# Four runs of constant matmuls put into TensorE's first waits of an eight-core normalise, project and gate kernel

## The chip, the cores and the metric

The kernel runs on the eight cores of one Trainium2 chip, with one launch. Each core runs the same program on its own inputs. The metric is the device time of the slowest core in microseconds, the median of three runs; lower is better.

## What is computed

`x` is (2, 2048, 2048) in float32. Cut to what matters:

```python
xn = layernorm(x, axis=-1)                       # eps 1e-5, no scale, no shift
q = transpose(xn, (2, 0, 1))                     # for every position l: 2 x c
prob = softmax(einsum('lnc,lmc->lnm', q, q) / sqrt(c))
s = xn + transpose(einsum('lnm,lmc->lnc', prob, q), (1, 2, 0))
base = einsum('bsd,od->bso', xn, W_base) + b_base            # 2048 x 2048 weights
weights = sparsemax(einsum('bsd,ed->bse', xn, W_router) + b_router)   # 8 experts
h = einsum('bsd,edr->bser', xn, lora_A)                      # rank 16
g = silu(base + einsum('bser,bse,ero->bso', h, weights, lora_B))
out = x + s * g
```

## The kernel before

The eight cores are four groups of channels by two halves of the positions. Each core reads all of `x` as 32 tiles of 128 rows by 2048 (`x_nat`), since the 2x2 scores of a position need the sums over all channels. Tiles 0 to 7 are the core's own tokens (1024 of them): these are normalised, turned by TensorE, split into two f16 halves (`yt_hi`, `yt_lo`) and multiplied with the weights. Tiles 8 to 31 only go into the scores. The output is 16 groups `f`, each 128 output features by 512 tokens; for each, `base` (L1314) issues 16 x 3 matmuls (hi by hi, lo by hi, hi by lo), `lora` (L1334) adds three more, ScalarE's `gate` (L671) takes the silu, and VectorE's `difference`, `half_s`, `times_gate` (L1003, L1008, L1017) and `add_x` of VectorE or GpSimd put the output together.

Each engine has its own list of steps, written out by hand: the order of the calls is the order of the work on that engine, and semaphores join them. SyncE's list (L316 to L433) issues all DMAs in one queue, each after the waits that its buffer needs.

The start is the part that the change touches. The names of its steps:

- VectorE: `stats(0..1)` (L847; the mean and variance of a tile are out at L858, with `s_mv`), `normalise(0)` (L891, L894), `tile_lo` (L909, L913; the low half of four turned blocks), `normalise(1)`, `scales` (L860; here for the LoRA and router weights, first instruction L865), `lora_b_scale`, `products(0)` (L986, L991 and L993), `block_scale(0)` (L906, first instruction L867), `aug_lo(0..3)` (L876, L880 and L882), `weights_lo(0, 0..1)` (L896, L903), `tile_lo(1, 1)`, `stats(2, 0)`, `block_scale(1)` (L867 again), `stats(2, 1)`, two `tile_lo`, `weights_lo(0, 2)` and `weights_lo(0, 3)`.
- ScalarE: `squares_aug(0)` (L575, L578), `tile_hi(0, 0..2)` (L644, L647), `squares_aug(1)` (L578, L581), `tile_hi(0, 3)`, `squares(0, 0)` (L589, L595), `tile_hi(1, 0)`, `aug_hi(0)`, `squares(0, 1)` (L595, L598), `aug_hi(1..3)`, `weights_hi(0, 0..1)` (L600, L607), `squares(1, 0..1)`.
- TensorE: `transposes(t, k)` (L1235, L1245) turns four 128x128 blocks of tile t into one of three `tp` banks; `total_aug` (L1271) and `total(b)` (L1279, L1284) add sums of squares over the partitions with matmuls of 1 or 3 columns, from which VectorE takes a power of two as a scale for the f16 split; `hidden(t)` (L1256) issues 16 pairs of matmuls, 272 columns (L1265) and 136 columns (L1267) of the augmented matrix, each quarter of them waiting for one `tile_lo` and one `aug_lo`; `base(0, 0, 4, half=0)` issues 12 matmuls of 256 columns and waits for `weights_lo(0, 0)`; `total(1)` comes after those 12.
- SyncE: the queue stands at `load_w(2, 0)` (L332) and then `load_w(2, 1)` (L333, issued at L282), which reuses the raw weight buffer and waits for `weights_lo(0, 1)` and then `weights_lo(0, 3)`. Behind it stand `load_b(1)`, `load_rest(4)`, `load_rest(5)`, `load_own(5)` and all later loads.

PSUM has eight banks: three `z`, three `tp`, `hb` (hidden and the totals) and `red`. The first use of `red` is `reduce(0)` (L1295), after `transposes(6, 0)`; it starts its sums afresh. `ones` is a 128x128 tile of 1.0 in float32, set by GpSimd at the start (`s_const`), and `ident` the identity.

Two later steps are spoken of: `reduce(r)` waits for GpSimd's `fold(r)` (L492, L497), and after `reduce(7)` and `dots` (L1305) VectorE computes `hp` (L982), which the output steps of all 16 groups need.

Of the kernel before, what the change touches and what calls it, by code (L numbers as in the profile page):

```python
# [15 lines left out]
def build(nc, x_nat, w_t, a_t, r_t, lora_b, bias_t, b_router, x_t, out_t):  # L16
# [4 lines left out]
    F32, F16, BF16, U32 = mybir.dt.float32, mybir.dt.float16, mybir.dt.bfloat16, mybir.dt.uint32  # L21
# [3 lines left out]

    TILES, P, L = x_nat.shape
    OB, _, KB, _ = w_t.shape
    PAIRS = TILES // 2
    C = PAIRS * P
# [29 lines left out]
    with ExitStack() as ctx:  # L59
        def sb(name, shape, dt=F32):  # L60
            return ctx.enter_context(nc.sbuf_tensor(name, shape, dt))

        def sem(name):
            return ctx.enter_context(nc.semaphore(name))

        def bank(name):
            return ctx.enter_context(nc.psum_tensor(name, [P, CH], F32))
# [20 lines left out]
        ones = sb("ones", [P, P])  # L88
# [49 lines left out]
        red = bank("red")  # L138
# [12 lines left out]
        s_mv = sem("s_mv")  # L151
# [46 lines left out]
        def chunks(t, size):  # L198

            return [part[:, c:c + size] for part in (own_cols(t), rest_cols(t)) for c in range(0, HL, size)]  # L200
# [3 lines left out]
        def tp_index(t, k):  # L204
            return NQ * t + k + len([m for m in MIX_AFTER if m <= t])
# [5 lines left out]
        def pieces(b):  # L211
            return 4 if b < 2 else 2

        def pieces_before(b):
            return sum(pieces(k) for k in range(b))
# [19 lines left out]
        def z_bank(f, half=None):  # L235

            return z[f % ZBANKS] if f < GROUPS - 1 or half != 1 else tp[(tp_index(OWN, 0) + 1) % TPBANKS]
# [994 lines left out]
        def _(pe):  # L1232
            mm = nc.tensor.matmul

            def transposes(t, k):  # L1235
                i = tp_index(t, k)
                piece = 1 if k < NQ // 2 else 2
                if t < DVE_NORMS:
                    pe.wait_ge(s_vnorm, 2 * t + piece)
                else:  # L1240
                    pe.wait_ge(s_norm, 2 * (t - DVE_NORMS) + piece)
                if i >= TPBANKS:
                    pe.wait_ge(s_lo, i - TPBANKS + 1)
                for a, chunk in enumerate(chunks(t, P)[4 * k:4 * k + 4]):
                    last = nc.tensor.transpose(tp[i % TPBANKS][:, a * P:(a + 1) * P], chunk, ident[:, :])  # L1245
                last.then_inc(s_tp, 1)
# [3 lines left out]
            def bank_read():  # L1250
                if hiddens:
                    pe.wait_ge(s_hraw, hiddens)
                if totals:
                    pe.wait_ge(s_scale, totals)

            def hidden(t):  # L1256

                nonlocal hiddens
                bank_read()
                hiddens += 1  # L1260
                for k in range(KB):
                    if k % 4 == 0:
                        pe.wait_ge(s_lo, tp_index(t, k // 4) + 1)
                        pe.wait_ge(s_alo, k // 4 + 1)
                    mm(hb[:, 0:2 * AUG], yt_hi[:, k, t * P:(t + 1) * P], a_hl[:, k, :, :].rearrange("p h r -> p (h r)"),  # L1265
                       start=(k == 0), stop=False)
                    last = mm(hb[:, 0:AUG], yt_lo[:, k, t * P:(t + 1) * P], a_hl[:, k, 0, :], start=False,  # L1267
                              stop=(k == KB - 1))
                last.then_inc(s_h, 1)

            def total_aug():  # L1271
                nonlocal totals
                pe.wait_ge(s_ssq, 3)
                totals += 1
                mm(sums[:, 0:1], ones[:, :], ssq[:, 0:1], start=True, stop=False)
                mm(sums[:, 0:1], ones[:, :], ssq[:, 1:2], start=False, stop=True)
                mm(sums[:, 1:2], ones[:, :], ssq[:, 2:3], start=True, stop=True).then_inc(s_sum, 1)

            def total(b):  # L1279
                nonlocal totals  # L1280
                pe.wait_ge(s_ssq, 3 + 3 * (b + 1))
                bank_read()
                totals += 1
                mm(sums[:, 2 + 3 * b:5 + 3 * b], ones[:, :], ssq[:, 3 + 3 * b:6 + 3 * b], start=True, stop=True)\  # L1284
                    .then_inc(s_sum, 1)
# [19 lines left out]
            def dots():  # L1305
# [5 lines left out]
                                               ident[:, :])  # L1311
                last.then_inc(s_dots, 1)

            def base(f, first=0, end=KB, half=None):  # L1314

                ob, tb = groups[f]
                w = ob % WRING
                tiles = range(TPB * tb, TPB * (tb + 1)) if half is None else range(TPB * tb + 2 * half, TPB * tb + 2 * half + 2)
                cols = slice(tiles[0] * P, (tiles[-1] + 1) * P)
                out = z_bank(f, half)[:, cols.start - tb * CH:cols.stop - tb * CH]  # L1320
                if first == 0 and f >= ZBANKS:
                    pe.wait_ge(s_g, f - ZBANKS + 1)
                for k in range(first, end):
                    if k % 4 == 0:
                        pe.wait_ge(s_lo, tp_index(tiles[-1], k // 4) + 1)
                    if k % (KB // pieces(ob)) == 0:
                        pe.wait_ge(s_wlo, pieces_before(ob) + pieces(ob) * k // KB + 1)
                    ks = slice(k * P, (k + 1) * P)

                    mm(out, w_hi[:, w, ks], yt_hi[:, k, cols], start=(k == 0 and (half != 1 or f == GROUPS - 1)), stop=False)  # L1330
                    mm(out, w_hi[:, w, ks], yt_lo[:, k, cols], start=False, stop=False)  # L1331
                    mm(out, w_lo[:, w, ks], yt_hi[:, k, cols], start=False, stop=False)  # L1332
# [10 lines left out]

            pe.wait_ge(s_const, CONST)
            pe.wait_ge(s_ident, 1)
            transposes(0, 0)
            transposes(0, 1)
            transposes(0, 2)
            transposes(0, 3)
            total_aug()  # L1350
            transposes(1, 0)
            transposes(1, 1)
            total(0)
            transposes(1, 2)
            transposes(1, 3)
            hidden(0)
            base(0, 0, 4, half=0)
            total(1)
            base(0, 4, 8, half=0)
            hidden(1)  # L1360
            base(0, 8, 16, half=0)
            base(1, 0, 4, half=0)
            transposes(2, 0)
# [148 lines left out]
```

## Time and profile before

| | us |
|---|---|
| median of 3 runs | 266.43 |
| the three runs | 266.98, 266.43, 265.96 |
| the profiled execution's own time | 266.96 |
| its span on the slowest core (core 7) | 265.1 |
| spans of the eight cores | 261.3, 264.2, 259.2, 263.5, 264.3, 261.6, 259.3, 265.1 |
| TensorE busy on core 7 | 235.1 (89%) |
| VectorE busy | 226.9 (86%) |
| ScalarE busy | 163.6 (62%) |
| GpSimd busy | 139.3 (53%) |
| read from HBM by core 7 | 47.78 MB |

All profile figures are of core 7 where no core is named. Times on the trace count from the first instruction of that core. The span is 1.9 us shorter than the profiled execution's own time, which includes what lies around the first and the last instruction. A matmul's busy time includes its way through the array, and the next one starts before it ends; the distance between two starts is what a matmul costs. In the lists of instructions, a bracket gives the idle time of the engine before the line and what ended it.

### The profile page before, as it was taken

What the parts mean: (1) busy time and instruction counts of PE and PEld (TensorE: products, weight loads), DVE (VectorE), ACT (ScalarE), POOL (GpSimd) and SP (SyncE); (2) the same over time, 40 slices, a digit from 0 to 9 for tenths busy, and PEclk for the clock granted to TensorE, in tenths of its full rate; (3) what the DMA queues carried; (4) which work ended last, traced back from release to release, by engine and by line L of the source; (5) the groups of instructions that cost most, each with busy time, mean ns of one, the idle gap of its engine ahead of it and who ended that gap; (6) DMA issues with size and microseconds to landing.
All of it is one profiled execution on the core that took longest, in us unless ns stands there. A gap on an engine that the chain in (4) does not pass through costs nothing.

```text
span 265.1 us, 4263 instructions; the slowest of 8 cores (259.2 to 265.1 us)
## 1 busy us (share of the span) xinstructions
PE 235.1 (89%) x1445; PEld 136.9 (52%) x1445; DVE 226.9 (86%) x388; ACT 163.6 (62%) x276; POOL 139.3 (53%) x227
## 2 busy tenths in 40 slices
PE   0056999999999999999979999989979999999992
PEld 0045789889975745444424444434414444444681
DVE  0779899899889979899996795999456999999996
ACT  1069778996976779889879996886362604110100
POOL 2240043259400674649286928689478629299440
PEclk9995699999999999999999999999997999999998
DMA  5999828999999999999988989993003052871463
GB/s 111 282 272 332 253 60 197 223 255 180 372 229 143 277 310 239 219 231 198 260 252 179 363 182 215 244 302 151 0 0 119 2 152 85 232 244 41 132 226 121
DMA packets 17302, 52.26 MB, mean 197 GB/s; under 512 B 2176, under 2 KB 2688, under 8 KB 17280
## 3 DMA queue, kind: packets, MB, share of 16 engines
q1 hardware_dynamic: 17280, 51.99, 72.4%
q8 instruction: 12, 0.20, 0.3%
q14 instruction: 10, 0.08, 0.1%
HBM read 47.78 MB, written 4.19 MB: 196 GB/s over the span
## 4 chain that ended last, share of the span: by engine, by line
PE 27%; DVE 26%; DMA 19%; POOL 11%; issue 8%; ACT 5%; DVEq 2%; SPq 1%; ACTq 0%; POOLq 0%
DMA xo<-x_nat 14%; DVE xo L1014 8%; POOL xo L497 5%; DMA xr<-x_nat 5%; PE hb L1265 5%; PE z L1330 4%; PE z L1331 4%; PE z L1332 4%; PE tp L1245 4%; DVE bn L855 3%; DVE xo L1006 3%; DVE w_lo L903 2%; PE hb L1267 2%; PE red L1301 2%; ACT junk L626 2%
## 5 line engine op out<-in xcount | busy, mean ns | idle before, releaser
L1330 PE MATMUL z<-yt_hi,w_hi 128*128 128x512 f16 (+1 forms) x288 | 101.2, 351 | 0.7 <-ACT g L679 0.7
L1331 PE MATMUL z<-yt_lo,w_hi 128*128 128x512 f16 (+1 forms) x288 | 101.0, 351 | 0.0
L1332 PE MATMUL z<-yt_hi,w_lo 128*128 128x512 f16 (+1 forms) x288 | 100.9, 350 | 0.0
L497 POOL TENSOR_TENSOR xo<-xo 128x1024 f32<-128x1024 f32 x16 | 37.6, 2365 | 36.3 <-DVE xo L993 17.9
L1330 PEld LDWEIGHTS z<-yt_hi,w_hi 128*128 128x128 f16 x288 | 28.6, 99 | 29.3 <-issue 4.3
L855 DVE BATCH_NORM_STATS2 bn<-xo 128x6 f32<-128x512 f32 x50 | 31.6, 674 | 11.7 <-DMA xo<-x_nat 11.7
L1332 PEld LDWEIGHTS z<-yt_hi,w_lo 128*128 128x128 f16 x288 | 28.3, 98 | 25.7 <-issue 0.6
L1331 PEld LDWEIGHTS z<-yt_lo,w_hi 128*128 128x128 f16 x288 | 28.3, 98 | 24.0 <-issue 0.3
L467 POOL TENSOR_SCALAR ve<-mv 128x2 f32<-128x2 f32 (+1 forms) x20 | 7.2, 361 | 48.6 <-DVE mv L858 46.2
L855 DVE BATCH_NORM_STATS2 bn<-xr 128x6 f32<-128x512 f32 x50 | 31.9, 679 | 0.9 <-DMA xr<-x_nat 0.8
L679 ACT ACTIVATE g<-z,bias,unscale 128x512 f32<-128x512 f32 (+1 forms) x16 | 11.9, 758 | 30.5 <-PE z L1342 30.5
L1265 PE MATMUL hb<-a_hl,yt_hi 128*128 128x272 f16 x128 | 25.4, 293 | 1.5 <-DVE a_hl L882 0.8
L513 POOL TENSOR_TENSOR xo<-xo,xr 128x512 f32<-128x512 f32 x11 | 17.1, 1568 | 18.2 <-DMA xr<-x_t 9.9
L903 DVE SCALAR_TENSOR_TENSOR w_lo<-w_raw,scale,w_hi 128x1024 f16<-128x1024 f32 (+1 forms) x20 | 23.9, 1203 | 2.6 <-ACT w_hi L607 2.6
L1014 DVE SCALAR_TENSOR_TENSOR xo<-xo,hp 128x256 f32<-128x256 f32 x32 | 25.9, 847 | 0.0
L1267 PE MATMUL hb<-a_hl,yt_lo 128*128 128x136 f16 x128 | 24.5, 232 | 0.0
L607 ACT ACTIVATE w_hi<-w_raw,scale 128x1024 f16<-128x1024 f32 (+1 forms) x20 | 19.1, 970 | 8.6 <-DVE scale L874 8.6
L998 DVE SCALAR_TENSOR_TENSOR xo<-xo,rstd 128x1024 f32<-128x1024 f32 x12 | 17.7, 1476 | 7.3 <-ACT xo L663 7.3
L1245 PE MATMUL tp<-ident,xo 128*128 128x128 f32 x64 | 10.2, 300 | 15.1 <-DVE xo L894 14.8
L507 POOL TENSOR_TENSOR xo<-yt_hi,yt_lo 128x512 f32<-128x512 f16 x16 | 21.0, 1343 | 2.0 <-PE red L1301 1.9
L913 DVE TENSOR_TENSOR yt_lo<-tp,yt_hi 128x512 f16<-128x512 f32 x32 | 20.3, 671 | 1.6 <-ACT yt_hi L647 1.5
L647 ACT ACTIVATE yt_hi<-tp 128x512 f16<-128x512 f32 x32 | 17.7, 592 | 6.3 <-PE tp L1245 6.3
(134 smaller groups left out, 397.6 us busy)
## 6 DMA issues: line engine op xcount, KB each, us to landing
xo<-x_nat SPq DMA_DIRECT2D x32, 512.0 KB, 10.1
xr<-x_nat SPq DMA_DIRECT2D x32, 512.0 KB, 11.0
w_raw<-w_t SPq DMA_DIRECT2D x16, 512.0 KB, 12.9
xr<-x_t SPq DMA_DIRECT2D x16, 256.0 KB, 4.5
out_t<-xo SPq DMA_DIRECT2D x15, 256.0 KB, 2.7
g<-a_t SPq DMA_DIRECT2D x2, 512.0 KB, 11.7
b_pre<-lora_b SPq DMA_DIRECT2D x1, 320.0 KB, 6.0
out_t<-xo SPq DMA_DIRECT2D x2, 128.0 KB, 1.9
```

Of the source, the lines that this page charges most:

```text
L497: q.tensor_tensor(second, second, first, ALU.add).then_inc(s_fold, 1)
L507: q.tensor_tensor(final(f)[1], yt_hi[:, ob, tokens(tb)], yt_lo[:, ob, tokens(tb)], ALU.add)\
L855: v.bn_stats(bn[:, slot, c, :], chunks(t, CH)[c])
L903: v.scalar_tensor_tensor(out=w_lo[:, b % WRING, part], in0=w_raw[:, b % RAWRING, part], scalar=one, in1=w_hi[:, b % WRING, part], op0=ALU. ...
L913: v.tensor_tensor(yt_lo[part], tp[i % TPBANKS][:, :].rearrange("p (k r) -> p k r", k=4), yt_hi[part], ALU.subtract).then_inc(s_lo, 1)
L1014: v.scalar_tensor_tensor(out=y, in0=d, scalar=hp[:, n * OB + ob:n * OB + ob + 1], in1=y, op0=ALU.mult, op1=ALU.add).then_inc(s_s, 1)
L1245: last = nc.tensor.transpose(tp[i % TPBANKS][:, a * P:(a + 1) * P], chunk, ident[:, :])
L1265: mm(hb[:, 0:2 * AUG], yt_hi[:, k, t * P:(t + 1) * P], a_hl[:, k, :, :].rearrange("p h r -> p (h r)"), start=(k == 0), stop=False)
L1267: last = mm(hb[:, 0:AUG], yt_lo[:, k, t * P:(t + 1) * P], a_hl[:, k, 0, :], start=False, stop=(k == KB - 1))
L1330: mm(out, w_hi[:, w, ks], yt_hi[:, k, cols], start=(k == 0 and (half != 1 or f == GROUPS - 1)), stop=False)
L1331: mm(out, w_hi[:, w, ks], yt_lo[:, k, cols], start=False, stop=False)
L1332: mm(out, w_lo[:, w, ks], yt_hi[:, k, cols], start=False, stop=False)
```

## The change

A helper `warm(n)` issues n matmuls of 256 columns in f16. Both operands are the tile `ones`, read as f16 (128 stationary columns, 256 moving ones), and the result goes to columns 0 to 255 of the bank `red`, where nobody reads it. It is called four times in TensorE's list: 16 times before the first transposes (behind an added wait for the statistics of tile 0, `s_mv` at 1), 5 times between the transposes of tile 0 and `total_aug`, 14 times between `transposes(1, 1)` and `total(0)`, and 8 times between `transposes(1, 3)` and `hidden(0)`. That is 43 matmuls and one wait. No other engine's list is changed.

```diff
@@ -1311,6 +1311,13 @@
                                                ident[:, :])
                 last.then_inc(s_dots, 1)
 
+            warm_f16 = ones[:, :].bitcast(F16)
+
+            def warm(n):
+
+                for _ in range(n):
+                    mm(red[:, 0:2 * P], warm_f16[:, 0:P], warm_f16[:, :], start=True, stop=True)
+
             def base(f, first=0, end=KB, half=None):
@@ -1343,16 +1350,21 @@
             pe.wait_ge(s_const, CONST)
             pe.wait_ge(s_ident, 1)
+            pe.wait_ge(s_mv, 1)
+            warm(16)
             transposes(0, 0)
             transposes(0, 1)
             transposes(0, 2)
             transposes(0, 3)
+            warm(5)
             total_aug()
             transposes(1, 0)
             transposes(1, 1)
+            warm(14)
             total(0)
             transposes(1, 2)
             transposes(1, 3)
+            warm(8)
             hidden(0)
             base(0, 0, 4, half=0)
             total(1)
```

## Rows read from the trace of the kernel before

**Rows 1.** The chain that ended last, core 7, in order of time

```profile
27.06 0.39 PE hb L1265
...
34.14 0.60 DVE bn L855
...
37.74 0.67 DVE w_lo L903
38.43 0.33 SPq L282
...
40.68 11.84 DMA xo<-x_nat
...
208.45 1.03 DVE hp L982
```

**Rows 2.** VectorE's list at its second wait for TensorE, cores 1, 3, 4, 7

```profile
33.41 0.16 DVE L867 TENSOR_REDUCE tot<-hb 128x1 f32<-128x3 f32 x1 [0.68 <-PE hb L1284]
...
33.38 0.16 DVE L867 TENSOR_REDUCE tot<-hb 128x1 f32<-128x3 f32 x1 [0.45 <-PE hb L1284]
...
33.30 0.16 DVE L867 TENSOR_REDUCE tot<-hb 128x1 f32<-128x3 f32 x1 [0.82 <-PE hb L1284]
...
33.46 0.16 DVE L867 TENSOR_REDUCE tot<-hb 128x1 f32<-128x3 f32 x1 [1.44 <-PE hb L1284]
```

**Rows 3.** Stretch of core 7: PE, PEld, DVE, ACT, POOL busy, PEclk, DMA share, GB/s

```profile
35.00:40.00 5.00, 4.87 (x52) 4.17 (x50) 4.92 (x10) 3.64 (x7) 3.04 (x8) 1.00 0.06 21
```

**Rows 4.** TensorE's list on core 7, 14 to 35 us: start, duration, instruction

```profile
14.81 1.94 PE L1245 MATMUL tp<-ident,xo 128*128 128x128 f32 x8 [14.81 <-DVE xo L894]
16.55 1.52 PE L1245 MATMUL tp<-ident,xr 128*128 128x128 f32 x8
19.62 0.38 PE L1275 MATMUL hb<-ssq,ones 128*128 128x1 f32 x2 [1.55 <-ACT a_hl L581]
...
27.06 0.39 PE L1265 MATMUL hb<-a_hl,yt_hi 128*128 128x272 f16 x1 [0.80 <-DVE a_hl L882]
...
27.35 0.43 PE L1265 MATMUL hb<-a_hl,yt_hi 128*128 128x272 f16 x1
...
27.69 0.43 PE L1265 MATMUL hb<-a_hl,yt_hi 128*128 128x272 f16 x1
...
32.81 0.27 PE L1330 MATMUL z<-yt_hi,w_hi 128*128 128x256 f16 x1
32.92 0.27 PE L1331 MATMUL z<-yt_lo,w_hi 128*128 128x256 f16 x1
...
33.14 0.28 PE L1284 MATMUL hb<-ssq,ones 128*128 128x3 f32 x2
...
34.59 0.28 PE L1265 MATMUL hb<-a_hl,yt_hi 128*128 128x272 f16 x1
...
34.77 0.28 PE L1265 MATMUL hb<-a_hl,yt_hi 128*128 128x272 f16 x1
```

**Rows 5.** Stretches of core 7, columns as in rows 3

```profile
18.00:20.00 2.00, 0.45 (x5) 0.38 (x4) 1.84 (x4) 2.00 (x7) 0.00 (x0) 1.00 0.97 301
20.00:22.00 2.00, 1.70 (x13) 1.29 (x12) 1.67 (x8) 2.00 (x6) 0.00 (x0) 0.73 1.02 414
```

**Rows 6.** TensorE's list on core 4

```profile
24.78 0.58 PE L1284 MATMUL hb<-ssq,ones 128*128 128x3 f32 x2 [2.06 <-ACT junk_b L598]
...
27.52 0.39 PE L1265 MATMUL hb<-a_hl,yt_hi 128*128 128x272 f16 x1 [0.35 <-DVE a_hl L882]
```

**Rows 7.** VectorE's list: core 7 at 10.11, 20.49 and 26.17 us; core 4 at 20.95

```profile
10.11 0.26 DVE L858 BATCH_NORM_AGGREGATE mv<-bn 128x2 f32<-128x24 f32 x1
...
20.49 0.16 DVE L865 TENSOR_SCALAR tot<-hb 128x2 f32<-128x2 f32 x1
...
26.17 2.73 DVE L882 SCALAR_TENSOR_TENSOR a_hl<-g,scale,a_hl 128x512 f16<-128x512 f32 x4
...
20.95 0.16 DVE L865 TENSOR_SCALAR tot<-hb 128x2 f32<-128x2 f32 x1 [0.69 <-PE hb L1277]
```

## The prediction

> **What bounds the kernel now.** I read the chain of waits first, since the page's busy shares (TensorE 89%, VectorE 86%) are averages over stages. In the chain [rows 1] the start hangs on TensorE: it runs through `hidden(0)` from 27.06 us, reaches VectorE at 34.14, passes VectorE's `weights_lo` at 37.74, and with it the DMA queue at 38.43 and the next tile load at 40.68. From there it goes over loads, folds and VectorE's output steps to the end; `hp` is ready at 208.45. What the reader is to see is the short joint: `total(1)` on TensorE, then `block_scale(1)`, `stats(2, 1)`, two `tile_lo` and two `weights_lo` on VectorE, then the load that waits for them. TensorE issues `total(1)` at 33.14 [rows 4], the queue moves at 38.8 (38.43 plus the issue of one load): 5.66 us. All eight cores show 5.65 or 5.66 us there. Between 35 and 40 us the DMA engines are busy for 0.06 of the time [rows 3]. So what arrives before this joint moves the loads behind it, and nothing else in flight would hide it.
>
> Second, who waits at the joint. VectorE stands idle before the scale of block 1 for 1.44 us on core 7, 0.82 on core 4, 0.68 on core 1 and 0.45 on core 3, each time for TensorE's L1284 [rows 2]. These four are the later cores of their pairs (263.5 to 265.1 us against 259.2 to 261.6), so they set the time. The idle is all that a faster `hidden(0)` alone can give: beyond it VectorE is the bound, since from 20.49 to 32.02 us no idle time on core 7's VectorE is put down to another engine.
>
> Third, why TensorE is late. A pair of `hidden` matmuls (272 and 136 columns) costs 27.69 - 27.35 = 0.34 us at 27 us and 34.77 - 34.59 = 0.18 us at 34 us [rows 4]. That is the low clock (1.2 GHz) and the high one (2.4 GHz). The column of the granted clock needs care: it reads 1.00 up to the first record of a core, yet the first eight transposes cost 16.55 - 14.81 = 1.74 us, 0.218 each, twice the later 0.110. On core 7 the clock was high from 17.5 to 20.9 us [rows 5], low again to 31.2, then high. Core 5 did the same; the other six stayed low from the start to about 29 to 30 us. What came before the rise on core 7 was 2.7 us of transposes, before the fall a stretch with 1.55 us idle [rows 4] and the narrow `total_aug`, and before the last rise the dense pairs of `hidden(0)`.
>
> **The change, part by part.** Nothing is removed or moved; 43 matmuls and one wait come in. The trace has no such matmul on the low clock. At the high one, 256 columns cost 32.92 - 32.81 = 0.11 us [rows 4]. At the low one, the pair of 408 columns in 0.34 us gives, as an estimate, 256 / 408 x 0.34 = 0.213 us.
>
> *16 before the first transposes.* They wait for L858, done at 10.37 us on core 7 [rows 7], and take 16 x 0.213 = 3.41 us, so they end at about 13.9, before 14.81 [rows 4], when VectorE's L894 releases the transposes. The distance from L858 to the transposes is 4.4 to 5.1 us on the eight cores. Cost: nothing; if that cover were gone, up to 3.4 us. The added wait has nobody behind it but these transposes.
>
> *5 before `total_aug`.* 1.07 us low, 0.55 high, into an idle of 1.55 us on core 7 [rows 4] and 1.1 on the others. Cost: nothing. For the low clock this leaves only some 0.05 us on the six others.
>
> *14 before `total(0)`.* 2.98 us low, 1.54 high, into an idle of 2.06 us on core 4 [rows 6]. High: hidden. Low: 0.92 us late.
>
> *8 before `hidden(0)`.* 1.70 us low, 0.88 high, into 0.35 us on core 4 and 0.80 on core 7 [rows 4, 6]. High: `transposes(1, 2)` and `(1, 3)` then also take 0.88 instead of 1.74, which makes room: hidden. Low: 1.35 us late on core 4.
>
> *What the clock gives.* With the dummies TensorE works nearly without a break from 10.5 to 18.4 us, so I expect the clock to be high at some moment between 14 and 19.5 on nearly every core, and the 14 and the 8 to hold it. Between what it may give, nothing and all that is cold now, I price by rows.
> (a) `total_aug`: cold cores have VectorE idle for 0.69 us before L865 at 20.95 (core 4), core 7 with the high clock has none [rows 7]. Counted from each core's first transposes L865 starts after 6.28 us on core 4 and 5.68 on core 7. Gain 0.6 us on a core that was cold there; none on core 7, which had it.
> (b) `hidden(0)`: on core 7 it starts at 27.06. Hot, its quarters of 4 x 0.175 = 0.70 us keep pace with `aug_lo` (2.73 / 4 = 0.68 us each from 26.17 [rows 7]), so it ends near 29.9 instead of 31.8. Then 12 x 0.11 = 1.3 us of `base`, and `total(1)` is issued at 31.2 instead of 33.14: 1.9 us earlier. VectorE is ready at 33.46 - 1.44 = 32.02 [rows 2], a little after the result reaches it (31.2 + 0.32 = 31.5). So 1.44 us are gained at the joint and some 0.5 go unused; what is late next is VectorE's own list.
> (c) Everything behind the joint moves by the same amount. The loads that VectorE needs sooner have landed; the queue is idle then; no step after 39 us has a fixed time. The 0.6 us of (a) and the idle together give 0.82 + 0.6 = 1.4 on core 4, 0.68 + 0.6 = 1.3 on core 1, 0.45 + 0.6 = 1.05 on core 3.
>
> **Sum.** Core 7: 265.1 - 1.44 = 263.7, still the slowest, with the others at 262.5 to 262.9. Against the profiled execution 266.96 - 1.44 = 265.5. That execution stood 0.5 above the median of 266.43; taken off the median, 266.43 - 1.44 gives **265.0 us**.
>
> A rule speaks against it. What the rows show: on core 7 the high clock came after nothing but transposes had run on TensorE. The Trainium skill says in "TensorE: Matmul & The Clock Gate", section "Part 4: PE-mode transpose", that transposes do not count as work for the clock in the way matmuls do. By that rule only the dummies would raise it and the sixteen transposes would let it drop, which ends in the slower case below; this trace disagrees, with the rise at 17.5 us on cores 5 and 7.
>
> **The rivals.**
> *Late clock (0.20).* On a core that sets the end the clock rises only after `total_aug`, during the 14. Then (a) fails and only the idle at the joint is gained. Core 7 then loses its lucky 0.6: 1.44 - 0.6 = 0.84. Time 265.6. For it: before the change two of eight cores rose early and six did not, though all ran the same transposes; the moment is not in the program's hand, and eight cores must all be early. Against it: the added work is nearly gapless.
> *Early clock (0.12).* The clock is high before the first transposes. Then `tile_hi(0, 2)` no longer waits for TensorE (two idles of 0.26 us on ScalarE), about 0.6 us more: 1.44 + 0.6 = 2.04, time 264.4. Against it: the gap of 0.9 us and more behind the 16.
> *No difference (0.10).* The gain is made at 38 us and given back, because cores of a pair share the memory and the later one is bound by its loads up to 180 us, or the clock falls again in the gaps before `hidden(0)`. Time 266.4. For it: core 7 fell at 20.9, and again at 198.4 after waits of 0.73 and 1.26 us for GpSimd. Against it: core 3 kept the clock through a wait of 1.7 us at 133 us, and DMA idles before the joint on every core.
> *Slower (0.08).* The place is the two short gaps before `total(0)` and `hidden(0)`. If the clock is low there, the 14 cost 0.92 and the 8 cost 1.35 us: `hidden(0)` starts 2.3 us later, and if it is then as cold as now the end is 268.7. It decides from the point where `total(1)` is issued later than 33.14; a hot `hidden(0)` gives back 1.9, so both must fail. Against it: low dummies are the densest work of the start, and should raise the clock themselves.
>
> **How the numbers follow.** The forecast has 0.50, its own range 264.6 to 265.4, the rivals 0.20, 0.12, 0.10 and 0.08. Runs of this kernel differ by 1.0 us, so a median of three may be off by 0.4, and a change of 0.5% (1.33 us) is about what a measurement can tell from none; the bound is 265.1. The range takes in the early case less the scatter, 264.0, and the late and the unchanged case, 266.6; it leaves out the slower case and the far ends. Faster by over 0.5%: a little over half of the forecast's 0.50, the early 0.12, and a tenth of the late case: 0.46. Slower by over 0.5%: 0.08. Between: 0.46.
>
> **What would show it.** In the new profile: the 16 at 0.213 us each and ended before the transposes; pairs of `hidden(0)` 0.175 us apart from the first one on; no idle on VectorE before L867 at 32 us; `total(1)` to `load_b(1)` longer than 5.66 us, as VectorE's list sets it; the queue moving at 37.3 to 37.5 instead of 38.8 on cores 1, 3, 4 and 7; `hp` and the end earlier by the same. The prediction is wrong if pairs at 0.34 us stay, if `hidden(0)` starts later than now, or if the queue moves earlier and `hp` does not.

## The result, and the profile after

The changed kernel takes 263.99 us, the median of 11 runs (263.48 to 265.85); beside it the kernel before took 266.98. The ratio is 0.9895 with an interval of 0.9865 to 0.9925, so the change takes 2.0 to 3.6 us off, about 2.8. Some executions of these kernels show a much lower granted clock on some of the cores and take up to 302 us; the ratios leave them out. The forecast was 1.44 us, so the direction and the place are what was predicted and the size is too small: 263.99 us lies on the lower edge of the range (264.0 to 266.6), and a gain of over 0.5% had been given a chance of 0.46.

The profiled execution took 264.48 us, 2.5 less than the one of before. Its slowest core is core 5, not core 7. From the page of the profile after: the span, three lines of busy time, and the row of the granted clock over the 40 slices.

```profile
span 262.7 us, 4349 instructions; the slowest of 8 cores (256.7 to 262.7 us)
...
PE 236.3 (90%) x1488; PEld 138.6 (53%) x1488; DVE 227.4 (87%) x388; ACT 163.0 (62%) x276; POOL 138.7 (53%) x227
...
PEclk9999999999999999999999999999999999999996
```

The busy shares hardly move, because a change of a joint at 38 us does not show in averages over the whole span. TensorE's list on core 5 does show it. It answers to [rows 4, 6].

```profile
10.78 3.57 PE L1319 MATMUL red<-ones 128*128 128x256 f16 x16 [10.78 <-DVE mv L858]
14.64 1.85 PE L1245 MATMUL tp<-ident,xo 128*128 128x128 f32 x8 [0.29 <-DVE xo L894]
16.33 0.60 PE L1245 MATMUL tp<-ident,xr 128*128 128x128 f32 x4
17.26 0.63 PE L1245 MATMUL tp<-ident,xr 128*128 128x128 f32 x4 [0.33 <-DVE yt_lo L913]
17.73 0.71 PE L1319 MATMUL red<-ones 128*128 128x256 f16 x5
...
18.99 0.38 PE L1275 MATMUL hb<-ssq,ones 128*128 128x1 f32 x2 [0.56 <-ACT a_hl L581]
...
20.59 1.69 PE L1319 MATMUL red<-ones 128*128 128x256 f16 x14
...
23.23 0.39 PE L1284 MATMUL hb<-ssq,ones 128*128 128x3 f32 x2 [0.95 <-ACT junk_b L598]
...
24.39 1.04 PE L1319 MATMUL red<-ones 128*128 128x256 f16 x8
...
26.44 0.28 PE L1265 MATMUL hb<-a_hl,yt_hi 128*128 128x272 f16 x1 [1.01 <-DVE a_hl L882]
...
26.61 0.28 PE L1265 MATMUL hb<-a_hl,yt_hi 128*128 128x272 f16 x1
```

The 16 take 3.57 us at the low clock and end before the first transposes, which wait another 0.29 us for VectorE. The eight transposes still take 1.85 us, the next groups of four 0.60 and 0.63 us, where four starts 0.218 apart [rows 4] alone would fill 0.87: the clock rose in between, at 16.2 us. The 5, 14 and 8 take 0.71, 1.69 and 1.04 us, all at the high clock, and TensorE is idle behind each of them until another engine releases it. The first pair of `hidden(0)` starts at 26.44, the next at 26.61: 0.17 us apart instead of 0.34 [rows 4]. All eight cores show this pace from the first pair to the last.

VectorE's list on the same core, where [rows 2] showed its idle time:

```profile
30.12 1.28 DVE L855 BATCH_NORM_STATS2 bn<-xo 128x6 f32<-128x512 f32 x2
31.31 0.14 DVE L867 TENSOR_REDUCE tot<-hb 128x1 f32<-128x3 f32 x1
```

L867 carries no bracket of idle time any more: it starts when VectorE's own `stats` are done, at 31.31 us. The result that it reads was there earlier, since `total(1)` was issued at 30.54. Then the chain that ended last, with SyncE's queue in it, and the stretch that answers to [rows 3], both of core 5:

```profile
25.63 2.65 DVE a_hl L882 x4
...
36.63 0.43 SPq L293
37.11 10.00 DMA xr<-x_nat
```

```profile
35.00:40.00 5.00, 5.00 (x49) 4.55 (x48) 4.94 (x9) 3.67 (x5) 1.89 (x5) 1.00 0.41 67
```

The load that closes the joint (`load_b(1)`, L293) is issued at 36.63 us; on core 7 before it was 38.80. The chain of [rows 1] went through `hidden(0)` on TensorE; now VectorE holds it from 25.63 us on. From `total(1)` to `load_b(1)` it takes 6.09 us where it took 5.66, on every core, since VectorE and no longer TensorE decides. And in the stretch from 35 to 40 us the DMA share is 0.41 instead of 0.06, because the tile loads start inside it.

The eight cores side by side tell where the size comes from. Times are us; the joint is the issue of `load_b(1)` counted from the core's own first transposes, which takes out how early its first tile arrived. These numbers are read from the lists of TensorE, VectorE and SyncE of each core, and the rise from the record of its granted clock.

| core | first transposes after | clock rose | L865, from them | joint before | joint after |
|---|---|---|---|---|---|
| 0 | 14.31 | 12.7 | 4.57 | 24.27 | 21.67 |
| 1 | 14.83 | 16.7 | 5.51 | 23.84 | 22.27 |
| 2 | 13.78 | 12.9 | 4.57 | 23.85 | 21.34 |
| 3 | 14.60 | 13.8 | 5.18 | 23.60 | 21.95 |
| 4 | 14.19 | 17.7 | 5.70 | 23.96 | 22.49 |
| 5 | 14.64 | 16.2 | 5.22 | 24.37 | 21.99 |
| 6 | 14.91 | 14.1 | 4.68 | 24.13 | 21.45 |
| 7 | 13.58 | 17.9 | 5.70 | 23.99 | 22.74 |

The mean of the joint falls from 24.00 to 21.99 us. Two groups stand out. Where the clock rose after the first transposes were through (cores 4 and 7) the joint is at 22.49 and 22.74; where it rose before they began (0, 2, 3 and 6) it is at 21.34 to 21.95, and the other two lie between. The first is about the forecast; the second is what the prediction had as the early-clock rival. Core 3 stands out in the second group, with L865 at 5.18 although its clock was high at 13.8: there ScalarE's `squares_aug(0)`, which stands ahead of `tile_hi`, starts only at 14.87 us, when its load has landed.

When the 16 run differs too, since each core's tile 0 arrives at its own time: they start at 8.9 to 11.3 us. That alone does not order the cores, as the 16 of core 7 start at 9.34 and the clock rises at 17.9, those of core 2 at 8.90 and it rises at 12.9. The table is of one execution of each kernel.

### The profile page after: what moved, and what is told of

It is laid out like the page before. It is cut to its first block, busy times and chain, and to the rows that moved or that the text cites. A ratio compares the mean times of both kernels' runs of the same rounds, so it can differ in the third digit from the quotient of the medians.

```text
span 262.7 us, 4349 instructions; the slowest of 8 cores (256.7 to 262.7 us)
## 1 busy us (share of the span) xinstructions
PE 236.3 (90%) x1488; PEld 138.6 (53%) x1488; DVE 227.4 (87%) x388; ACT 163.0 (62%) x276; POOL 138.7 (53%) x227
## 4 chain that ended last, share of the span: by engine, by line
DVE 31%; PE 24%; DMA 24%; issue 7%; POOL 4%; DVEq 4%; ACT 3%; SPq 2%; ACTq 0%
DMA xr<-x_nat 24%; DVE xo L1014 9%; PE z L1337 4%; PE z L1338 4%; PE z L1339 4%; DVE w_lo L903 4%; PE hb L1265 4%; PE tp L1245 4%; DVE xo L1006 3%; DVE bn L855 2%; POOL xo L497 2%; PE hb L1267 2%; PE red L1301 2%; DVEq L857 2%; DVE xo L1000 1%
## 5 line engine op out<-in xcount | busy, mean ns | idle before, releaser
L497 POOL TENSOR_TENSOR xo<-xo 128x1024 f32<-128x1024 f32 x16 | 37.6, 2362 | 38.2 <-DVE xo L993 17.9
L1337 PEld LDWEIGHTS z<-yt_hi,w_hi 128*128 128x128 f16 x288 | 28.6, 99 | 27.5 <-issue 3.4
L679 ACT ACTIVATE g<-z,bias,unscale 128x512 f32<-128x512 f32 (+1 forms) x16 | 11.9, 755 | 30.0 <-PE z L1349 29.9
L467 POOL TENSOR_SCALAR ve<-mv 128x2 f32<-128x2 f32 (+1 forms) x20 | 6.3, 317 | 45.7 <-DVE mv L858 43.5
L903 DVE SCALAR_TENSOR_TENSOR w_lo<-w_raw,scale,w_hi 128x1024 f16<-128x1024 f32 (+1 forms) x20 | 24.8, 1248 | 2.6 <-ACT w_hi L607 2.6
L513 POOL TENSOR_TENSOR xo<-xo,xr 128x512 f32<-128x512 f32 x11 | 16.4, 1505 | 18.2 <-DMA xr<-x_t 10.2
L1265 PE MATMUL hb<-a_hl,yt_hi 128*128 128x272 f16 x128 | 23.6, 279 | 1.9 <-DVE a_hl L882 1.0
L607 ACT ACTIVATE w_hi<-w_raw,scale 128x1024 f16<-128x1024 f32 (+1 forms) x20 | 19.1, 970 | 9.4 <-DVE scale L874 9.4
L998 DVE SCALAR_TENSOR_TENSOR xo<-xo,rstd 128x1024 f32<-128x1024 f32 x12 | 16.9, 1409 | 7.2 <-ACT xo L663 7.2
L1267 PE MATMUL hb<-a_hl,yt_lo 128*128 128x136 f16 x128 | 22.9, 223 | 0.0
L507 POOL TENSOR_TENSOR xo<-yt_hi,yt_lo 128x512 f32<-128x512 f16 x16 | 21.8, 1393 | 1.2 <-PE red L1301 1.2
L668 ACT ACTIVATE xo<-xo 128x1024 f32<-128x1024 f32 x16 | 16.5, 1048 | 5.5 <-DVE xo L1000 4.2
```

Of the source, the lines that this page charges most:

```text
L497: q.tensor_tensor(second, second, first, ALU.add).then_inc(s_fold, 1)
L507: q.tensor_tensor(final(f)[1], yt_hi[:, ob, tokens(tb)], yt_lo[:, ob, tokens(tb)], ALU.add)\
L607: a(w_hi[:, b % WRING, part], w_raw[:, b % RAWRING, part], ACT.Copy, scale=scale[:, 2 + b:3 + b])\
L903: v.scalar_tensor_tensor(out=w_lo[:, b % WRING, part], in0=w_raw[:, b % RAWRING, part], scalar=one, in1=w_hi[:, b % WRING, part], op0=ALU. ...
```

## Experiments

**The theory:** the dummies raise TensorE's clock ahead of `hidden(0)` and hold it there, and the joint at 38 us then comes earlier by what the cores waited, one for one with the end. **The rivals:** the added wait or the mere presence of the instructions changes the order of things; one dummy group alone would do; what is gained at the joint is given back later; the end follows TensorE's own list, which also gets ahead, and not the loads. The diffs are against the changed kernel; ratios are against runs of the kernel before on the same chip. "Mean joint" is the mean over the eight cores of the column above.

### Only the wait and the 16

```diff
             transposes(0, 3)
-            warm(5)
             total_aug()
...
-            warm(14)
             total(0)
...
-            warm(8)
             hidden(0)
```

> Only the 16 before the first transposes. Theory (the high clock has to be held until hidden(0)): the clock rises between 12 and 18 us as in the changed kernel, falls again in the idle before total(0), hidden(0) runs at 0.34 us a pair, the load behind weights_lo(0, 3) is issued 23.5 to 24.4 us after the first transposes as before, and the time is that of before, ratio 0.998 to 1.002. Rival (the early rise is what matters, the rest is spare): the load is issued 22 us after, ratio 0.990.

The ratio is 1.0024 (0.999 to 1.0059), the mean joint 23.53 us. On seven of eight cores the clock rose, at 11.9 to 18.7 us, and fell again at 18.8 to 22.1; on core 7 it did not rise before 30.1. TensorE's list on core 4 of this kernel:

```profile
19.86 1.07 PE L1245 MATMUL tp<-ident,xo 128*128 128x128 f32 x8
23.40 0.59 PE L1284 MATMUL hb<-ssq,ones 128*128 128x3 f32 x2 [2.48 <-ACT junk_b L598]
23.85 1.95 PE L1245 MATMUL tp<-ident,xr 128*128 128x128 f32 x8
```

and two stretches of that core, columns as in [rows 3]:

```profile
18.00:21.00 3.00, 2.08 (x17) 1.60 (x15) 2.75 (x10) 3.00 (x8) 0.00 (x0) 1.00 0.95 357
...
21.00:24.00 3.00, 0.60 (x3) 0.60 (x4) 2.92 (x5) 3.00 (x9) 0.00 (x0) 0.56 1.02 403
```

Eight transposes take 1.07 us at 19.86 and 1.95 us at 23.85. Between them TensorE was idle for 2.48 us, and the granted clock fell: its mean is 1.00 up to 21 us and 0.56 in the three us behind. That idle is not the whole cause: on core 4 the fall came at 21.4 us, less than half a us into it, and on cores 0, 2 and 5 at 19.1, 20.1 and 18.8 us, 0.6 to 1.3 us before the long idle began. `hidden(0)` then started at the low clock on every core, as before the change, and kept it until the clock rose again at 27.5 to 32.4 us. The joints spread from 22.01 us on core 1, where it rose first, to 24.45. An early rise by itself buys 0.5 us at the mean joint and nothing in the ratio; the later groups must hold it.

### Only the 14 and the 8

```diff
-            pe.wait_ge(s_mv, 1)
-            warm(16)
             transposes(0, 0)
...
-            warm(5)
             total_aug()
```

> Only the 14 before total(0) and the 8 before hidden(0). Theory: the clock rises between 22 and 28 us, total_aug stays at the low clock, so L865 still starts 6.28 us after the first transposes; hidden(0) runs hot on most cores and gives only VectorE's idle at the joint, 0.5 to 1.4 us less what the low-clock dummies cost: the load 22.9 to 23.6 us after the first transposes, ratio 0.995 to 0.999. Rival (hidden(0) is all of it): 22 us, ratio 0.990. Slower rival: dummies at the low clock delay hidden(0) by 1 to 2 us, ratio over 1.002.

The ratio is 0.996 (0.9935 to 0.9986), the mean joint 22.76 us, and it splits. On five cores the transposes alone had raised the clock at 17.1 to 19.0 us, and the joint is at 22.44 to 22.51 (cores 3 and 6 among them lost it at 20.5 and 21.6 us and had it back by 25.0, ahead of `hidden(0)`). On three it rose only at 25.2 to 26.0, and the joint is at 23.25: the late-clock rival, seen. TensorE's list on core 4, one of the three:

```profile
21.77 3.19 PE L1319 MATMUL red<-ones 128*128 128x256 f16 x14
24.76 0.43 PE L1284 MATMUL hb<-ssq,ones 128*128 128x3 f32 x2
...
26.11 1.04 PE L1319 MATMUL red<-ones 128*128 128x256 f16 x8
```

Here the 14 ran at the low clock, 3.19 us, and `total(0)` started as they ended instead of waiting: it came 10.83 us after the first transposes, 0.7 later than the 10.12 of the cores that were cold there before the change (25.03 against 14.91 us on core 1), and 1.8 later than the 9.05 of core 1 of this kernel, which had the high clock. The 0.7 is the price of low dummies in this gap, which the prediction put at 0.92. The 14 raised the clock as they ran, so the 8 and `hidden(0)` were at the high one: the two failures that the slower rival needs do not come together.

### The same instructions, one column wide

```diff
-                    mm(red[:, 0:2 * P], warm_f16[:, 0:P], warm_f16[:, :], start=True, stop=True)
+                    mm(red[:, 0:1], warm_f16[:, 0:P], warm_f16[:, 0:1], start=True, stop=True)
```

> All 43 dummies and the wait stay, but each writes 1 column instead of 256, so TensorE gets hardly any work in its waits. Theory (the clock is the cause): every core keeps the low clock at hidden(0), 0.34 us a pair, ratio 0.998 to 1.002. Rival (the added instructions or the wait move the order of the start): ratio 0.990 with the low clock.

The ratio is 1.0011 (0.9983 to 1.0038), the mean joint 24.18 us against 24.00 before, and `hidden(0)` starts on every core with pairs 0.340 us apart and keeps that pace until the clock rises at 28.9 to 32.2 us, as it did before the change. On four cores the clock had been high from about 18 us on, as on cores 5 and 7 before, and was lost again by 21.9. TensorE's list on core 1:

```profile
11.10 0.57 PE L1319 MATMUL red<-ones 128*128 128x1 f16 x16 [11.10 <-DVE mv L858]
14.83 1.97 PE L1245 MATMUL tp<-ident,xo 128*128 128x128 f32 x8 [3.17 <-DVE xo L894]
```

Sixteen of them are over in 0.57 us, and TensorE then waits for 3.17. The 43 instructions, their order and the added wait are all here, and the gain is gone. What counts is the time for which the dummies keep TensorE at work.

### The joint made late, by 24 and by 48 dummies

```diff
             base(0, 0, 4, half=0)
+            warm(24)
             total(1)
```

> The changed kernel with 24 more dummies right before total(1), at the high clock 24 x 0.11 = 2.6 us, of which 0.45 us are slack there. Theory (everything behind the joint moves with it): load_b(1) is issued 24.1 to 24.9 us after the first transposes, 2.2 us later than in the changed kernel, and the end moves by the same 2.2 us: ratio to the kernel before 0.996 to 1.000. Rival (the end is bound by the memory that the cores of a pair share, and by GpSimd): the end moves by less than 1 us, ratio 0.990 to 0.993.

> The changed kernel with 48 dummies before total(1), 5.2 us. Theory (the end moves with the joint, one for one): the load 27.1 us after the first transposes on the mean, 5.1 later than in the changed kernel and 2.6 later than with 24, and the end later by the same: ratio to the kernel before 1.009 to 1.013 if 24 dummies gave 1.001, or 1.012 to 1.016 from the measured 1.004. Rival (the end moves more than the joint, by 1.3 to 1.5 of it, since loads also meet other waits): 1.015 to 1.020.

These keep the change and add matmuls at the high clock just ahead of `total(1)`. With 24 it starts 19.00 us after the first transposes instead of 16.39 (core 4 of the changed kernel); the mean joint is 24.40 us, as expected, and the ratio 1.004 (1.001 to 1.0071), above the 0.996 to 1.000 that was expected. With 48 the joint is at 27.0 and the ratio 1.0105 (1.007 to 1.014). On core 5, TensorE's list with 24, then SyncE's load with 24, then with 48:

```profile
31.30 2.78 PE L1319 MATMUL red<-ones 128*128 128x256 f16 x24
```

```profile
39.57 0.43 SPq L293 DMA_DIRECT2D b_pre<-lora_b  x1
```

```profile
41.52 0.43 SPq L293 DMA_DIRECT2D b_pre<-lora_b  x1
```

The mean of the eight cores' spans over the timed runs is steadier than the slowest core of each, so the kernels can be laid beside each other by it, those of the sections below included. The table has differences in us: the mean joint from the kernel before (24.00), and the mean span from that of the kernel before measured beside it. For the change itself the spans of the kernel before are those beside the other kernels, 261.8 to 262.1 us.

| kernel | mean joint | mean span |
|---|---|---|
| the change | -2.0 | -2.2 to -2.6 |
| 14 and 8 alone | -1.2 | -1.3 |
| 16 alone | -0.5 | -0.5 |
| one column wide | +0.2 | -0.1 |
| change and 24 | +0.4 | +0.2 |
| change and 48 | +3.0 | +2.8 |
| transposes as dummies | -2.4 | -2.6 |
| more dummies | -2.5 | -2.6 |
| more dummies, and at the column sums | -2.4 | -1.9 |
| change without the 16 | -1.5 | -1.8 |
| change without the 8 | -1.5 | -2.2 |

A kernel with the high clock through all of `hidden(0)` but a late joint is no faster than the one before. From the change to the one with 48 the joint moves 5.0 us and the spans 5.0 to 5.3, and no row is off by more than 0.7; the joint is that of one execution, the span a mean over all. So the gain is neither the high clock elsewhere nor a saving after the joint; it comes with the joint, and nothing of it is seen to be given back. That answers the no-difference rival. The ratio with 24 is not so well met: from the change it moves by 0.0145, 3.9 us, where the joint moves 2.4, and these runs leave that excess on the slowest core unexplained.

In all these kernels `total(1)` on TensorE moves together with the load, so the table does not tell the loads from TensorE's own list. The trace does: behind the joint TensorE stands and waits for what the loads feed. Its list on core 5 after the change, at the next tile and at the last column sums:

```profile
49.35 0.29 PE L1265 MATMUL hb<-a_hl,yt_hi 128*128 128x272 f16 x1 [0.44 <-DVE yt_lo L913]
...
196.41 1.05 PE L1301 MATMUL red<-xo,ones 128*32 128x512 f32 x4 [1.26 <-POOL xo L497]
```

On core 7 before, the same two waits are 0.59 us at 55.95 and 1.26 us at 198.17. What TensorE alone gains ahead of such a wait is lost in it.

### Transposes as dummies

```diff
-                    mm(red[:, 0:2 * P], warm_f16[:, 0:P], warm_f16[:, :], start=True, stop=True)
+                    nc.tensor.transpose(red[:, 0:P], ident[:, :], ident[:, :])
```

> The changed kernel with each of the 43 dummies a transpose of the identity (128 columns of float32, 0.218 us at the low clock, 0.11 at the high one, as long as the f16 matmul) instead of a matmul of ones. Theory (what raised the clock on cores 5 and 7 of the kernel before was transposes, so they count): hidden(0) at 0.175 us a pair on all cores, the load 21.4 to 22.9 us after the first transposes, ratio 0.988 to 0.992. Rival, by the rule of the page on TensorE's clock gate that transposes don't count as work: the clock stays low at hidden(0) as in the run with one column, 24 us, ratio 0.999 to 1.004.

The ratio is 0.9927 (0.9899 to 0.9956), the mean joint 21.57 us. The clock rose at 12.0 to 14.8 us on seven cores and at 18.3 on core 6, and stayed high through `hidden(0)` on all. TensorE's list on core 4:

```profile
9.14 3.32 PE L1319 MATMUL red<-ident 128*128 128x128 f32 x16 [9.14 <-DVE mv L858]
...
13.99 1.09 PE L1245 MATMUL tp<-ident,xo 128*128 128x128 f32 x8 [1.53 <-DVE xo L894]
...
25.13 0.28 PE L1265 MATMUL hb<-a_hl,yt_hi 128*128 128x272 f16 x1 [1.07 <-DVE a_hl L882]
...
25.30 0.28 PE L1265 MATMUL hb<-a_hl,yt_hi 128*128 128x272 f16 x1
```

Up to 13.99 us this core's TensorE had run nothing but transposes, and the next eight take 1.09 us, the high clock. Transposes through the identity raise it here and, with the few matmuls of the totals between them, hold it through 25 us as well as the matmul dummies do. The Trainium skill, "TensorE: Matmul & The Clock Gate", section "Part 4: PE-mode transpose", says that transposes don't count as work for the clock in the way matmuls do; this kernel disagrees, with the rise at 12.0 us on core 4, a ratio of 0.9927 and a joint at 21.57 us. The ratio is a little above the 0.988 to 0.992 that was expected, and its interval reaches into that range.

### More dummies: is there something left?

```diff
             pe.wait_ge(s_ident, 1)
+            pe.wait_ge(s_xo[0], 16)
+            warm(14)
             pe.wait_ge(s_mv, 1)
             warm(16)
+            pe.wait_ge(s_rstd, 1)
+            warm(8)
+            pe.wait_ge(s_mv, 2)
+            warm(6)
             transposes(0, 0)
```

> More dummies ahead of the first transposes: 14 when the first half of tile 0 has landed, 16 after its statistics, 8 after its factors, 6 after the statistics of tile 1; the other three runs as in the changed kernel. Theory (the sooner the clock is high for sure, the more of the early case is gained): high before the first transposes on all cores, the load 21.3 to 21.7 us after them against 22.0 on the mean of the changed kernel, ratio 0.986 to 0.989. Rival (the dummies now reach into the first transposes, or the clock falls between them): the load at 22 us or later, ratio 0.990 or more.

The ratio is 0.9923 (0.989 to 0.9956), not to be told from the change's 0.9895. The mean joint is 21.48 us; on seven cores it is at 21.28 to 21.61, as expected, but the ratio is outside the 0.986 to 0.989 of the theory and where the rival had it. The clock rose at 8.9 to 13.7 us. TensorE's list on core 0:

```profile
6.46 4.96 PE L1319 MATMUL red<-ones 128*128 128x256 f16 x30 [6.46 <-DMA xo<-x_nat]
11.95 1.70 PE L1319 MATMUL red<-ones 128*128 128x256 f16 x14 [0.52 <-POOL nmr L482]
13.48 1.08 PE L1245 MATMUL tp<-ident,xo 128*128 128x128 f32 x8
```

The first transposes already run at the high clock, which was meant. But the other half of the rival came true as well: on cores 3 to 7 the dummies reach into the first transposes. On core 5 VectorE's L894 releases them at 14.41 us, and TensorE's list has

```profile
15.37 0.71 PE L1245 MATMUL tp<-ident,xo 128*128 128x128 f32 x5
```

The delays there are 0.3 to 1.0 us. The column "joint" counts from the first transposes and so leaves them out; counted from the end of the releasing L894 the mean joint is 21.87 us here, 22.04 in the changed kernel and 24.15 before. So the extra dummies gain 0.2 us at the joint, not the 0.5 that the first count shows.

Besides, a high clock gained so early was lost again on three cores: on core 0 from 23.3 to 26.7 us (its joint is at 22.30), on core 6 from 20.0 to 23.4, on core 7 from 18.8 to 22.2. Two stretches of core 6:

```profile
16.00:19.00 3.00, 1.94 (x17) 1.40 (x14) 2.44 (x4) 2.98 (x8) 1.24 (x6) 1.00 0.92 223
...
20.00:23.00 3.00, 3.00 (x17) 2.45 (x16) 2.75 (x9) 2.91 (x7) 0.00 (x0) 0.50 0.97 389
```

From 16 to 19 us TensorE works 1.94 of 3.00 at 1.00; from 20 to 23 it is busy all the time at 0.50. So on this core the low clock shows behind the gaps, while the next work is already running.

The second kernel adds to this one dummies ahead of three column-sum steps near 133 and 197 us, where the profile before also showed falls (at 198.4 us on core 7). They go to another unused bank.

```diff
+            fill = {(3, 1): 10, (7, 0): 5, (7, 1): 10}
...
                 for n in range(2):
+                    if (r, n) in fill:
+                        warm(fill[r, n], tp[0])
                     pe.wait_ge(s_fold, 2 * r + n + 1)
```

> The fuller start plus 10 dummies ahead of the second half of reduce(3), 5 ahead of reduce(7) and 10 ahead of its second half, into a free tp bank. Theory (the falls of the clock near 133 and 197 us on some cores come from these waits and cost about 1 us where they happen on a slow core): no fall between 60 and 250 us on any core, the time from the load to hp not over 169 us on any, ratio 0.002 to 0.004 below the fuller start. Rival (these falls are hidden by GpSimd, which is late there anyway): same ratio.

TensorE's list on core 4 of it, and on core 7 of the kernel before, whose L1301 is the same step:

```profile
196.04 1.26 PE L1323 MATMUL tp<-ones 128*128 128x256 f16 x10
197.24 1.05 PE L1303 MATMUL red<-xo,ones 128*32 128x512 f32 x4
```

```profile
198.17 1.73 PE L1301 MATMUL red<-xo,ones 128*32 128x512 f32 x4 [1.26 <-POOL xo L497]
```

The wait of 1.26 us for GpSimd is filled and the slow step of 1.73 us is gone, and no core falls at 133 or 197 us. The expectation of no fall at all between 60 and 250 us missed: on core 6 the clock fell at 64.9 us, and from the load to `hp` it took 171.1 us there and 169.1 on core 4, over the 169. The ratio is 0.9916 (0.9884 to 0.9947), the same as without these, and the mean span 0.7 us longer. Filling these waits gained nothing that can be measured, which fits TensorE's idle there being spare.

### Without the 16, and without the 8

```diff
-            pe.wait_ge(s_mv, 1)
-            warm(16)
             transposes(0, 0)
```

> The changed kernel without its first run of 16 and without the wait (5, 14 and 8 stay). Theory (the 16 give the early rise and with it the hot first transposes, which is what the prediction left out of its sum): the clock rises at 17 to 20 us on most cores, L865 starts 5.7 us after the first transposes, the load 22.4 to 22.7 us after them on cores that rise in time and 23.2 on the rest; ratio 0.993 to 0.996, the size the prediction gave for the whole change. Rival (the 16 do nothing): joint and ratio as in the changed kernel, 22.0 us and 0.990.

The ratio is 0.9939 (0.9911 to 0.9967). The transposes and the 5 raise the clock at 17.4 to 19.2 us on all eight cores, and the joint is at 22.45 us on seven and 22.65 on core 0. TensorE's list on core 1:

```profile
16.51 1.93 PE L1245 MATMUL tp<-ident,xr 128*128 128x128 f32 x8
18.25 0.73 PE L1319 MATMUL red<-ones 128*128 128x256 f16 x5
19.58 0.38 PE L1275 MATMUL hb<-ssq,ones 128*128 128x1 f32 x2 [0.60 <-ACT a_hl L581]
```

The second eight transposes are slow to the end, the 5 behind them are mostly fast, and `total_aug` runs at the high clock. The mean joint is 1.5 us earlier than before. This kernel does what the sum of the prediction priced, the high clock from `total_aug` on: the joints of cores 7, 4, 1 and 3 come 1.52, 1.52, 1.39 and 1.16 us earlier, where the prediction had 1.44, 1.4, 1.3 and 1.05. The 16 are worth the other 0.5 us at the mean joint (22.48 to 21.99). In the time that is a difference of 0.9939 to 0.9895, whose intervals overlap.

```diff
             transposes(1, 3)
-            warm(8)
             hidden(0)
```

> The changed kernel without its last run of 8. Theory (each idle stretch has to be filled to hold the clock): on part of the cores the clock falls before or at hidden(0), whose pairs then cost 0.34 us again, the load 23.5 to 24.5 us after the first transposes there; ratio 0.993 to 0.999. Rival (an idle of some 2 us after the second transposes is short enough, the 8 are spare): no fall, ratio 0.990.

The ratio is 0.9917 (0.989 to 0.9944), lower than the 0.993 to 0.999 that was expected and with an interval that overlaps the change's. The mean joint is 22.51 us. The trace tells more than the time: on three of eight cores the clock fell, at 25.6 to 27.0 us, and their joints are at 22.56, 24.34 and 22.72 us, the other five at 21.5 to 22.5. TensorE's list on core 4, the worst:

```profile
26.38 0.38 PE L1265 MATMUL hb<-a_hl,yt_hi 128*128 128x272 f16 x1 [1.89 <-DVE a_hl L882]
...
26.67 0.43 PE L1265 MATMUL hb<-a_hl,yt_hi 128*128 128x272 f16 x1
...
27.01 0.43 PE L1265 MATMUL hb<-a_hl,yt_hi 128*128 128x272 f16 x1
```

A hot TensorE makes its own gap: the transposes finish sooner, so the wait for VectorE's L882 grows to 1.89 us, and the clock is lost where it is needed. The idle is 1.81 to 1.94 us on all eight cores, and five of them kept the clock, so the idle makes the loss possible and not certain. With the 8 it is 0.8 to 1.1 us, and no core of the changed kernel lost the clock there. The worth of the 8 in the time of the whole kernel is not settled by these runs.

## Why the prediction was right, and which term was too small

**The place.** The joint was read rightly: from `total(1)` over VectorE to the load of block 1. Moving it moves the mean spans by the same amount within 0.7 us, both ways.

**The low clock of the start.** The column of granted clock reads 1.00 there, the pace of the transposes (0.218 us each) says 1.2 GHz, and the pace was right: with the clock high before them eight take 1.09 us instead of 1.94.

**The dummies cost nothing.** The 16 took 3.57 us, where the prediction had 3.41. On core 1 they end just as the transposes can start. TensorE's list there:

```profile
11.29 3.57 PE L1319 MATMUL red<-ones 128*128 128x256 f16 x16 [11.29 <-DVE mv L858]
14.83 1.97 PE L1245 MATMUL tp<-ident,xo 128*128 128x128 f32 x8
```

There is no idle left between the two: the transposes start 0.05 us after the L894 that releases them, as on the other cores. The cover was thinner than the prediction read it: from L858 to the transposes it is 3.7 us on core 1 of this execution and 4.0 to 5.4 on the others, not 4.4 to 5.1. It was just enough, with 0 to 1.6 us over, and in the kernel with more dummies it was not. The 5, 14 and 8 were hidden at the high clock, as forecast. The low price of the 14 was seen in one experiment: 3.19 us against 2.98, and 0.7 us late against 0.92.

**Step (a), `total_aug`.** L865 came 5.7 us after the first transposes on the cores with the latest rise, as the prediction had it (6.28 to 5.68).

**Step (b), `hidden(0)` and the 1.44 us.** Its pace of 0.175 us for a pair, VectorE without idle time before L867, some 0.45 us unused (`total(1)` at 30.54, its result at about 30.86 by the 0.32 us of the prediction, L867 at 31.31) and a way to the load that is longer than 5.66 us (6.09) came out as written. Its size is met by the kernel without the 16, core by core.

**The term that was mis-sized** is what the clock gives ahead of `total_aug`. The sum took "the clock to be high at some moment between 14 and 19.5" and put nothing in for the first sixteen transposes; their gain stood only in the early-clock rival, at 0.6 us and with a chance of 0.12, because of the gap behind the 16. In the profiled execution four of eight cores were high before the first transposes and two rose during them; the gap did not stop it. The mechanism was as the rival told it. ScalarE's list on core 0 after:

```profile
15.01 1.57 ACT L647 ACTIVATE yt_hi<-tp 128x512 f16<-128x512 f32 x3
```

and on core 4 before:

```profile
15.79 0.60 ACT L647 ACTIVATE yt_hi<-tp 128x512 f16<-128x512 f32 x1
16.64 0.60 ACT L647 ACTIVATE yt_hi<-tp 128x512 f16<-128x512 f32 x1 [0.26 <-PE tp L1245]
```

The three `tile_hi` run together in 1.57 us, where two of them had waited 0.26 us each (the other of these two at 17.50). On core 0 L865 starts at 4.57 instead of 5.7 us after the transposes. So where the clock is high in time the term is 1.1 us, not 0.6: the rival counted the two waits of 0.26 us and left out that the first `tile_hi` also waits for the slow transposes. Core 4 after, where the clock rose too late:

```profile
15.35 0.60 ACT L647 ACTIVATE yt_hi<-tp 128x512 f16<-128x512 f32 x1 [0.42 <-PE tp L1245]
```

Half of the cores had that gain, and it measured 0.5 us at the joint on the mean. The load moved from 38.80 us on the slowest core before (core 7) to 36.63 on the slowest after (core 5), 2.17 us instead of 1.44. These are two different cores; core 7 itself, where the clock rose late, gained 1.25 us at the joint, and its first tile also arrived 1.2 us earlier than in the execution before. The mean over the eight cores, 2.0, is the safer number.

**Step (c).** One for one, as predicted, within the 0.7 us of the table. The measured 2.8 us is 0.8 more than the 2.0 of the mean joint; its interval reaches down to 2.0. From the load to `hp` it takes 167.1 us before and 166.0 after on the mean of the cores, but over all kernels that distance lies between 165.7 and 167.2 with no relation to the joint, so the rest is not shown to be anything.

**Luck.** The moment of the rise was said not to be in the program's hand, and it was not: that four cores of the profiled execution rose before their first transposes is what the sum lacked, 0.5 us at the mean joint.

**The rivals.** Late clock: seen on three cores when the 16 and the 5 were gone, and priced about right (0.74 us at the joint of core 7, against 0.84). Early clock: half of what happened, and priced too low. No difference: refuted by the late joints. Slower: not seen; in the kernel with the 14 and the 8 alone the clock rose while the low 14 ran. The last case, a clock that drops during the sixteen transposes, did not come: on cores 0, 2, 3 and 6 it stayed high through them.

**Left open.** Which stretch of work loses the clock isn't settled by the program alone: the same kernel, in the same execution, keeps it on one core and loses it on another.

## What to carry to other kernels

When an engine waits for a TensorE that runs at half pace in a stage full of short gaps, constants multiplied into an unused bank during those gaps can buy the pace back, if each group ends before its release comes. Read the clock from the duration of a known instruction, and price the gain by the idle time of the engine that waits for TensorE, not by the time that TensorE saves: without the 16, `total(1)` on core 7 came 1.95 us earlier after the first transposes and the load 1.52. One group that raises the clock is worth little if a later gap loses it again before the stage that counts. Count a joint from the event that releases the stage, not from the first instruction behind the dummies, or a delay that they cause stays hidden.

## What the hardware showed that was not expected

- The granted clock reads 1.00 ahead of the first record of a core, also while eight transposes take 1.94 us instead of 1.09.
- The clock rises at different moments on cores that run the same program with the same dummies: from 12.7 to 17.9 us in the changed kernel, though the first transposes lie within 1.4 us of each other; two cores whose 16 start at 8.90 and 9.34 us rise at 12.9 and 17.9.
- With the 16 alone it fell on seven of eight cores at 18.8 to 22.1 us, though no single idle stretch of TensorE from 16 to 26 us is longer than 2.65 us, and on three of them before that stretch began; without the 8 it fell on core 4 at 25.6 us, inside an idle stretch of 1.89 us that seven other cores had too, five of them with no loss.
- Transposes alone raised it, at 12.0 to 14.8 us on seven cores.
- Filling the waits at 133 and 197 us, where the clock fell, gained nothing that could be measured.
